# Attention and expert kernel on eight cores: whole-array jobs in even slots, weighted values of two units in odd ones

## The chip, the cores and the metric

The kernel runs on all 8 cores of one Trainium2 chip. Each core takes one element of the batch (x of 256 x 128, context of 1601 x 128) and the whole of the weights; the cores exchange nothing. The metric is the device time in microseconds of the slowest core.

## The reference

Per core: a gated cross attention with 16 heads of 64, then a gated mixture of a shared expert and 7 routed ones, of which each token takes two.

```python
def xattn(inputs_q, inputs_kv, Wq, bq, Wk, bk, Wv, bv, Wo, bo):
    q = einsum('bsd,dhf->bshf', inputs_q, Wq) + bq        # 256 x 16 x 64
    k = einsum('bsd,dhf->bshf', inputs_kv, Wk) + bk       # 1601 x 16 x 64
    v = einsum('bsd,dhf->bshf', inputs_kv, Wv) + bv
    q = q / sqrt(64)
    probs = softmax(einsum('bqhf,bkhf->bhqk', q, k), axis=-1)
    return einsum('bqhf,hfd->bqd', einsum('bhqk,bkhf->bqhf', probs, v), Wo) + bo

def expert(x, wg, wu, wd):                                # hidden size 352
    return silu(x @ wg) * (x @ wu) @ wd

x = x + tanh(g_xattn) * xattn(layernorm(x), ctx, ...)
x = x + tanh(g_ffn) * (shared expert + top 2 of 7 experts by sigmoid scores, weighted)(layernorm(x))
```

## The kernel before

There is one core program with an instruction list for each engine, written out by hand, and semaphores between them. Three stages follow each other: a prologue (layer norm, transposes, the first keys, values and row maxima), a loop over attention, and the experts.

**Attention.** The heads go in 8 pairs j; the two heads of a pair lie in the two halves of the 128 partitions. The 1601 keys are 13 tiles of 128 (the last has 65), taken in 7 units u of two tiles (the last of one). A slot (j, u) is one turn of the loop on each engine. In it TensorE writes the scores of unit (j, u) with keys on the partitions: `scores` (L987 a product of ones and the row maxima, L993 the keys against the queries in three passes of split fp32r parts). ScalarE takes their exponentials into `probs`, a ring of four units (`exponentials`, L484). Ahead of that, TensorE computes the scores of a later unit with queries on the partitions, for the row maxima alone: `maxima` (L963). VectorE reduces them (`unit_maximum`, L622), and per pair takes the row maximum (L631), which TensorE transposes (`transpose_maxima`, L972) and VectorE copies into `mrow` (`maximum_rows`, L635). The probabilities go against the values in `weighted_values` (L1011) into the PSUM bank PV: stationary operand 128 x 64, so that two matmuls with outputs in different partition halves stand side by side in the array. POOL adds the units' probabilities up (`add_probabilities`, L395, L398, L401; `fold_probabilities`, L406), TensorE sums them over the partitions (`sum_probabilities`, L1022), VectorE takes the reciprocal and the product with the gate (`denominators`, L640, L644). ScalarE copies PV to SBUF (`copy_o`, L489), TensorE multiplies it by Wo (`project`, L1031), and VectorE adds the four results, each scaled, to x (`accumulate`, L654). For the last pair VectorE does POOL's additions (L679, L682, L685, L691).

**Jobs of the whole array.** Key groups K(j, c), 512 context rows (66 in the last), value groups V (two tiles), queries q, all by `split3` (L897), the transposed maxima mT, the sums and the projection run as matmuls over all of the array. ScalarE writes the high part of each key, query or expert (`keys_hi` L464, `queries_hi` L459, `expert_hi` L496 and L497), VectorE the low part (`keys_lo` L615, `queries_lo` L609, `expert_lo` L670 and L671), and the bank is free after that; values are copied by ScalarE alone (L470).

**What sets the order.** `small_jobs`, `keys_in`, `maxima_in`, `value_group` and the list FIRST say what stands in which slot. `bank_order` deals the jobs out in that order over two rings of PSUM banks: R (5 banks) for scores and maxima, one bank per head, and W (2 banks) for the rest. A job waits for the job that had its bank one ring earlier (`freed_by`). EXPERT_IN says in which slots an expert's weights are split. Maxima run one slot ahead (unit (j+1, u+1) in slot (j, u)), weighted values one unit behind.

Of the kernel before, what the change touches and what calls it, by code (L numbers as in the profile page):

```python
# [74 lines left out]
def small_jobs(j, u):

    jobs = []
    if keys_in(j, u):
# [12 lines left out]

FIRST = ["xnT", "bias", ("ctx", 0), ("q", 0), ("ctx", 1), ("K", 0, 0), ("ctx", 2), ("K", 0, 1), ("ctx", 3),
         ("M", 0, 0), ("M", 0, 1), ("K", 0, 2), ("M", 0, 2), ("M", 0, 3), ("K", 0, 3), ("M", 0, 4), ("V", 0, 0), ("M", 0, 5),
         ("V", 0, 1), ("M", 0, 6), ("V", 0, 2), ("q", 1), ("V", 0, 3), ("K", 1, 0), ("V", 0, 4), ("mT", 0), ("V", 0, 5),
         ("M", 1, 0), ("V", 0, 6)]

def bank_order():

# [1116 lines left out]
```

## Time and profile before

| | |
|---|---|
| time, median of 3 runs | 253.17 us (253.15 to 253.57) |
| the profiled execution | 253.4 us |
| its span, slowest core (core 4) | 251.6 us |
| spans of the cores | 249.2 to 251.6 us |
| TensorE matmul / weight load | 240.0 us (95%) / 185.3 us (74%) |
| VectorE / ScalarE / POOL busy | 174.4 (69%) / 129.1 (51%) / 128.8 us (51%) |
| first scores begin, on core 4 | 32.46 us |
| layer norm behind the attention begins | 216.62 us |

Times in a row are microseconds from the span's start. Matmuls overlap, and the end of one is modelled, so that the distance between starts tells more than a duration. An fp32 matmul stands as two records. "idle before" is the engine's idle time just ahead of the row, with what ended it. In the chain of waits each piece follows the piece that released it.

### The profile page before, as it was taken

Reading aid. Unit: us, or ns where it says so; the run is one execution under the profiler, and the core shown is the slowest. Engines: PE = TensorE matmul, PEld = TensorE weight load, DVE = VectorE, ACT = ScalarE, POOL = GpSimd, SP = SyncE. Lnnn points to the kernel's source line nnn. Section 1 sums busy time; section 2 is a strip of 40 time slices with the busy share of each in tenths; the row PEclk is TensorE's granted clock in tenths of the full one; section 3 lists DMA queues with packets and bytes.
Section 4 is the critical chain, followed back from the end, with each engine's and each line's share of the span. In section 5 each row is a group of like instructions: output and inputs, shape, how many; then the busy total and the mean of one; then the engine's idle time right before and its main releaser. Section 6 shows DMA issues by size and latency. Waiting matters only on the chain.

```text
span 251.6 us, 5536 instructions; the slowest of 8 cores (249.2 to 251.6 us)
## 1 busy us (share of the span) xinstructions
PE 240.0 (95%) x2099; PEld 185.3 (74%) x2099; DVE 174.4 (69%) x340; ACT 129.1 (51%) x258; POOL 128.8 (51%) x92
## 2 busy tenths in 40 slices
PE   4978899999999999999999999999999998999994
PEld 4847677767776877777677776877676765899994
DVE  2388375356748696889597959896894166559875
ACT  2342475446354646664765566455634534066663
POOL 4496017689877465765757475667659400100000
PEclk9995999999999999999999999999999999799999
DMA  5990000000007003030311032000000000000000
GB/s 161 207 200 5 3 1 3 0 4 0 4 0 173 1 3 86 7 84 0 86 42 47 4 86 66 22 3 0 3 0 3 0 4 0 3 0 1 3 0 23
DMA packets 11369, 8.41 MB, mean 33 GB/s; under 512 B 1534, under 2 KB 10960, under 8 KB 11344
## 3 DMA queue, kind: packets, MB, share of 16 engines
q1 hardware_dynamic: 11024, 7.92, 13.3%
q8 instruction: 18, 0.29, 0.5%
q10 hardware_dynamic: 320, 0.14, 0.2%
q14 instruction: 7, 0.06, 0.1%
HBM read 7.92 MB, written 0.13 MB: 32 GB/s over the span
## 4 chain that ended last, share of the span: by engine, by line
PE 91%; DVE 5%; ACT 1%; DMA 1%; issue 1%; POOL 0%; DVEq 0%; ACTq 0%
PE PV L1011 20%; PE W L897 19%; PE R L993 14%; PE R L987 9%; PE R L1137 6%; PE R L963 5%; PE W L1031 3%; PE W L1022 3%; PE PV L1042 2%; PE PV L1169 2%; PE W L1169 1%; PE W L972 1%; DMA x<-in_x 1%; DVE cmax L622 1%; PE W L1137 1%; DVE kT L615 1%
## 5 line engine op out<-in xcount | busy, mean ns | idle before, releaser
L484 ACT ACTIVATE probs<-R 128x512 f32<-128x512 f32 (+1 forms) x112 | 57.3, 564 | 76.9 <-PE R L993 65.5
L622 DVE TENSOR_REDUCE cmax<-R 128x2 f32<-128x512 f32 (+1 forms) x112 | 65.4, 627 | 28.3 <-PE R L963 28.3
L398 POOL TENSOR_TENSOR den<-den,probs 128x1024 f32<-128x1024 f32 x28 | 66.6, 2377 | 33.2 <-ACT probs L484 32.3
L1011 PE MATMUL PV<-probs,vs 128*64 128x256 f32 (+1 forms) x416 | 57.0, 393 | 0.1
L993 PE MATMUL R<-qT,kT 64*128 64x256 f32 (+1 forms) x624 | 45.8, 276 | 0.0
L993 PEld LDWEIGHTS R<-qT,kT 64*128 64x128 f32 (+1 forms) x624 | 43.7, 181 | 2.0
L1011 PEld LDWEIGHTS PV<-probs,vs 128*64 128x64 f32 (+1 forms) x416 | 25.0, 136 | 18.0 <-ACT probs L484 6.2
L395 POOL TENSOR_TENSOR den<-probs 128x1024 f32<-128x1024 f32 x7 | 16.6, 2371 | 27.8 <-ACT probs L484 27.8
L897 PE MATMUL W<-ctxT,wk_s 128*128 128x512 f32 (+1 forms) x96 | 27.9, 400 | 0.0
L615 DVE SCALAR_TENSOR_TENSOR kT<-W,bcol,kT 128x512 fp32r<-128x512 f32 (+1 forms) x32 | 20.2, 630 | 10.7 <-ACT kT L464 10.7
L897 PE MATMUL W<-wv_s,ctxT 128*128 128x256 f32 (+1 forms) x156 | 26.7, 308 | 0.3 <-ACT vs L470 0.3
L987 PE MATMUL R<-mrow,ones_r 64*128 64x512 f32 (+1 forms) x112 | 26.6, 470 | 0.4 <-issue 0.4
L987 PEld LDWEIGHTS R<-mrow,ones_r 64*128 64x128 f32 (+1 forms) x112 | 10.1, 175 | 21.8 <-issue 14.1
L963 PE MATMUL R<-kT,qT 64*128 64x256 f32 (+1 forms) x224 | 23.2, 285 | 2.2 <-DVE cmax L622 1.6
L897 PEld LDWEIGHTS W<-wv_s,ctxT 128*128 128x128 f32 (+1 forms) x156 | 21.8, 200 | 1.8 <-ACT vs L470 0.7
L470 ACT ACTIVATE vs<-W 128x512 f32<-128x512 f32 (+1 forms) x28 | 15.8, 566 | 12.2 <-PE W L897 11.9
L464 ACT ACTIVATE kT<-W,bcol 128x512 fp32r<-128x512 f32 (+1 forms) x32 | 19.1, 596 | 4.7 <-PE W L897 4.6
L963 PEld LDWEIGHTS R<-kT,qT 64*128 64x128 f32 x224 | 17.9, 191 | 3.8 <-DVE cmax L622 2.1
L897 PEld LDWEIGHTS W<-ctxT,wk_s 128*128 128x128 f32 x96 | 15.3, 193 | 4.6
L1137 PE MATMUL R<-xnT,w_spare 128*128 128x256 f32 (+1 forms) x102 | 13.2, 279 | 0.0
L670 DVE TENSOR_TENSOR w_spare<-w_raw,w_spare 128x960 fp32r<-128x960 f32 x7 | 13.1, 1874 | 0.0
L406 POOL TENSOR_TENSOR den<-den 128x512 f32<-128x512 f32 x7 | 12.8, 1831 | 0.5
(136 smaller groups left out, 287.8 us busy)
## 6 DMA issues: line engine op xcount, KB each, us to landing
w_raw<-in_L_ffn_routed_gate SPq DMA_DIRECT2D x7, 176.0 KB, 2.5
w_raw<-in_L_ffn_routed_up SPq DMA_DIRECT2D x7, 176.0 KB, 2.4
wo<-in_L_xattn_Wo SPq DMA_DIRECT2D x2, 512.0 KB, 11.8
w_raw<-in_L_ffn_routed_down SPq DMA_DIRECT2D x14, 64.0 KB, 2.4
ctx_raw<-in_ctx SPq DMA_DIRECT2D x3, 256.0 KB, 3.8
wq_raw<-in_L_xattn_Wq SPq DMA_DIRECT2D x1, 448.0 KB, 7.3
wk_raw<-in_L_xattn_Wk SPq DMA_DIRECT2D x1, 448.0 KB, 8.5
wv_raw<-in_L_xattn_Wv SPq DMA_DIRECT2D x1, 384.0 KB, 9.6
```

Of the source, the lines that this page charges most:

```text
L395: pool.tensor_tensor(den[:, j % 2], probs[:, (U - 1) % RING], probs[:, U % RING], ALU.add).then_inc(den_added, 1)
L398: pool.tensor_tensor(den[:, j % 2], den[:, j % 2], probs[:, U % RING], ALU.add).then_inc(den_added, 1)
L464: act.activation(kT[:, j % 2, 0, at:at + n], w_bank(("K", j, c))[:, 0:n], ACT.Identity, bias=bcol[:, BK + j:BK + j + 1]).then_inc(k_hi, 1)
L484: act.activation(probs[0:n, U % RING, h, 0:m * SQ], r_bank(("S", j, u, h))[0:n, 0:m * SQ], ACT.Exp).then_inc(exp_done, 1)
L615: dve.scalar_tensor_tensor(kT[:, j % 2, 1, at:at + n], w_bank(("K", j, c))[:, 0:n], bcol[:, BK + j:BK + j + 1], kT[:, j % 2, 0, at:at + n] ...
L622: dve.tensor_reduce(cmax[:, j % 2, :, h, u], r_bank(("M", j, u, h)).rearrange("p (t k) -> p t k", t=QT)[:, :, 0:w], AX.X, ALU.max).then_in ...
L897: last = pe.matmul(o, stationary(s), moving(m), start=start and i == 0, stop=stop and i == 2)
L963: last = pe.matmul(banks[h][:, t * SQ:t * SQ + n], qT[rows, j % 3, 0, t * P:(t + 1) * P], kT[rows, j % 2, 0, at:at + n], start=True, stop= ...
L987: pe.matmul(banks[h][0:w, 0:m * SQ], ones_r[rows, 0:w], mrow[rows, j % 2, 0:m * SQ], start=True, stop=False, skip_group_check=True)
L993: last = pe.matmul(banks[h][0:w, i * SQ:(i + 1) * SQ], kT[rows, j % 2, s, at:at + w], qT[rows, j % 3, r, :], start=False, stop=(s, r) == P ...
L1011: last = pe.matmul(PV[side * DH:(side + 1) * DH, h * SQ:(h + 1) * SQ], vs[0:w, q % 2, kt, a, :], probs[0:w, U % RING, h, i * SQ:(i + 1) * ...
L1137: last = pe.matmul(o[0:n, :], expert(e)[:, s, part * HID + at:part * HID + at + n], xnT[:, m, :], start=(i == 0), stop=(i == 2))
```

## The change

- **Slots alternate** (`whole`). In slots with 7j + u even stand the jobs of the whole array and no weighted values; in the others the weighted values of the two units before and no jobs of the whole array (`values_after`; in an even pair, unit 6 of the pair before stays in slot 0). So a slot of an even pair differs from that of an odd one, and `keys_in`, `queries_in`, `rows_in`, `sums_in`, `project_in` and VALUES_IN are new tables.
- **Maxima** run two slots ahead. R has 4 banks instead of 5, W has 3 instead of 2. One exponential and one reduction treat both heads' banks at once.
- **Values by heads.** Head 0 goes to partitions 0 to 63 of PV and head 1 to 64 to 127, in 256 columns. So the projection of a pair is one matmul per query tile over both heads (2 instead of 4), and Wo lies with two heads on the partitions. The sums of the probabilities come with a stationary operand of ones 64 wide, so that they stand on all 64 partitions of each head. VectorE takes the reciprocal of that 128 x 256 block, multiplies it by the gate and the copied values (`normalise_values`), and only then does the projection run; one addition to x follows. In pair 7 the fold and the last addition are left to TensorE.
- **Prologue.** The context is transposed first, the filling transposes are gone, value groups stand between the maxima, and K(1, 1) and M(1, 1) come into it. The experts are split in other slots.
- The experts' stage takes other banks; its instructions are the same.

```diff
-FILL = (3, 3, 3)
-NR_BANKS, NW_BANKS = 5, 2
+NR_BANKS, NW_BANKS = 4, 3
-EXPERT_IN = {(j, u): 2 * (j - 2) + (u == 5) for j in range(2, 6) for u in (2, 5)}
+EXPERT_IN = {at: e for e, at in enumerate(((2, 3), (3, 3), (4, 3), (5, 3), (6, 2), (6, 5), (7, 1), (7, 3)))}
-VALUES_IN = ((1, 3, 4, 6), (3, 4, 6))
+VALUES_IN = ((0, 2, 4, 6), (1, 1, 5))
+def whole(j, u):
+    return (NU * j + u) % 2 == 0
...
+def keys_in(j, u):
+    e = 1 - j % 2
+    at = {1 - e: [(j + 1, 2)], 3 - e: [(j + 1, 3), (j + 2, 0)], (6 if e else 5): [(j + 2, 1)]}.get(u, [])
+    return [(jj, c) for jj, c in at if jj < NP]
+def sums_in(j, u):
+    return j - 1 if u == (2 if j % 2 else 3) and j else None
+def project_in(j, u):
+    return j - 1 if u == (3 if j % 2 else 4) and j else None
+def values_after(j, u):
+    if not whole(j, u):
+        units = [NU * j + u - 2, NU * j + u - 1]
+    else:
+        units = [NU * j - 1] if u == 0 else []
+    units = [(U // NU, U % NU) for U in units if U >= 0]
+    return [at for at in units if not (u == 1 and at[0] == j - 1)]
...
 exponentials:
-                act.activation(probs[0:n, U % RING, h, 0:m * SQ], r_bank(("S", j, u, h))[0:n, 0:m * SQ], ACT.Exp).then_inc(exp_done, 1)
+            act.activation(probs[0:n, U % RING, :, 0:m * SQ], r_banks(("S", j, u))[0:n, :, 0:m * SQ], ACT.Exp).then_inc(exp_done, 1)
 copy_o:
-            act.activation(o_sb[:, j % 2, :], PV[:, :], ACT.Copy).then_inc(o_copied, 1)
+            act.activation(o_raw[:, :], PV[:, 0:SQ], ACT.Copy).then_inc(o_copied, 1)
...
-        def denominators(j):
+        def normalise_values(j):
             dve.wait_ge(den_ps, j + 1)
-            dve.reciprocal(drec[:, :], w_bank(("den", j))[:, 0:2 * 2 * QT:2]).then_inc(den_read, 1)
+            dve.reciprocal(rden[:, :], w_bank(("den", j))[:, 0:SQ]).then_inc(den_read, 1)
...
-            dve.tensor_scalar(rden[:, j % 2, :], drec[:, :], tg[:, 0:1], None, ALU.mult).then_inc(rden_ready, 1)
+            dve.scalar_tensor_tensor(o_sb[:, j % 2, :], PV[:, 0:SQ] if j == NP - 1 else o_raw[:, :], tg[:, 0:1], rden[:, :],
+                                     ALU.mult, ALU.mult).then_inc(o_norm, 1)
...
+            for i in range(m):
+                for h in range(2):
+                    last = pe.matmul(PV[half_rows(h), 0:SQ], vs[0:w, q % 2, t0 + i, 2 * (j % 2) + h, :],
+                                     probs[0:w, U % RING, h, i * SQ:(i + 1) * SQ], start=(t0 + i == 0), stop=(t0 + i == KT - 1),
+                                     skip_group_check=True)
...
         def project(j):
             bank = w_for(("o", j))
-            pe.wait_ge(o_copied, j + 1)
+            pe.wait_ge(o_norm, j + 1)
-            for i in range(2 * QT):
-                h = i // QT
-                last = pe.matmul(bank[:, i * D:(i + 1) * D], o_sb[:, j % 2, i * P:(i + 1) * P], wo2[:, 2 * j + h, :], start=True, stop=True)
+            for t in range(QT):
+                last = pe.matmul(bank[:, t * D:(t + 1) * D], o_sb[:, j % 2, t * P:(t + 1) * P], wo2[:, j, :], start=True, stop=True)
```

How the instructions move on TensorE, in pair 4, slots 2 and 3. Before (L987, L993 scores, L963 maxima, L897 keys and values, L1022 sums, L1031 projection, L1011 weighted values):

```order
L987 MATMUL R<-mrow,ones_r 128x512 x2
L993 MATMUL R<-qT,kT 128x256 x12
L963 MATMUL R<-kT,qT 128x256 x4
L1022 MATMUL W<-ones,den 128x2 x4
L1031 MATMUL W<-wo,o_sb 128x128 x4
L1011 MATMUL PV<-probs,vs 64x256 x4
L987 MATMUL R<-mrow,ones_r 128x512 x2
L993 MATMUL R<-qT,kT 128x256 x12
L963 MATMUL R<-kT,qT 128x256 x4
L897 MATMUL W<-ctxT,wk_s 128x66 x3
L897 MATMUL W<-wv_s,ctxT 128x256 x6
L1011 MATMUL PV<-probs,vs 64x256 x4
```

After, an odd pair, slots 2 and 3 (L1033, L1039 scores, L1009 maxima, L943 keys, queries and values, L1055 weighted values, L1066 sums, L1091 projection):

```order
L1033 MATMUL R<-mrow,ones_r 128x512 x2
L1039 MATMUL R<-qT,kT 128x256 x12
L1009 MATMUL R<-kT,qT 128x256 x4
L1055 MATMUL PV<-probs,vs 64x256 x8
L1066 MATMUL W<-den,ones 64x256 x2
L1033 MATMUL R<-mrow,ones_r 128x512 x2
L1039 MATMUL R<-qT,kT 128x256 x12
L1009 MATMUL R<-kT,qT 128x256 x4
L943 MATMUL W<-ctxT,wk_s 128x66 x3
L943 MATMUL W<-xnT,wq_s 128x256 x3
L943 MATMUL W<-ctxT,wk_s 128x512 x3
L1091 MATMUL W<-wo2,o_sb 128x128 x2
```

The weighted values stand double in the one slot and not at all in the other; the projection stands three W jobs behind the 66-column key group, whose bank it takes, and a slot behind the sums.

On VectorE after the change, pair 6, slots 3 and 4 (L664 reduction, L721 and L722 an expert's low part, L685 reciprocal, L696 product, L673 row maximum, L705 addition to x):

```order
L664 TENSOR_REDUCE cmax<-R 128x2x2
L721 TENSOR_TENSOR w_spare<-w_raw,w_spare 128x960
L722 TENSOR_TENSOR w_spare<-w_raw,w_spare 96x128
L685 RECIPROCAL rden<-W 128x256
L696 SCALAR_TENSOR_TENSOR o_sb<-o_raw,tg,rden 128x256
L664 TENSOR_REDUCE cmax<-R 128x2x2
L673 TENSOR_REDUCE nmax<-cmax 128x2 x2
L705 TENSOR_TENSOR x<-W,x 128x256
```

The reciprocal and the product stand ahead of their slot's reduction, and here behind an expert; before, `denominators` stood behind the reduction and nothing on TensorE waited for it.

## Rows read from the trace of the kernel before

**Rows 1.** The page, part 4: the chain that ended last, by engine.
```profile
PE 91%; DVE 5%; ACT 1%; DMA 1%; issue 1%; POOL 0%; DVEq 0%; ACTq 0%
```

**Rows 2.** The chain from 90 to 130 us: start us, us, engine, tensor, line.
```profile
101.41 0.70 PE W L897 x6
...
104.49 0.90 PE W L897 x3
105.39 0.58 PE PV L1011 x4
...
110.64 0.98 PE W L1022 x8
111.62 1.00 PE W L1031 x8
112.62 1.01 PE PV L1011 x8
...
118.72 1.26 PE W L897 x9
```

**Rows 3.** Timeline of two slots, 109 to 118 us: start us, us, engine, line, operation.
```profile
109.19 0.50 PE L987 MATMUL R<-mrow,ones_r 64*128 64x512 f32 x2
...
110.23 0.41 PE L963 MATMUL R<-kT,qT 64*128 64x256 f32 x4
110.50 1.08 ACT L484 ACTIVATE probs<-R 128x512 f32<-128x512 f32 x2 [1.53 <-PE R L993]
...
110.66 1.29 DVE L622 TENSOR_REDUCE cmax<-R 128x2 f32<-128x512 f32 x2 [0.90 <-PE R L963]
...
111.67 2.37 POOL L398 TENSOR_TENSOR den<-den,probs 128x1024 f32<-128x1024 f32 x1 [0.90 <-ACT probs L484]
...
112.08 1.98 DVE L644 TENSOR_SCALAR rden<-drec,tg 128x4 f32<-128x4 f32 x1
```

**Rows 4.** Timeline from 208 to 218 us, the tail of attention.
```profile
209.70 0.33 PE L987 MATMUL R<-mrow,ones_r 64*65 64x256 f32 x2
...
216.62 0.48 DVE L583 BATCH_NORM_STATS2 stats<-x 128x6 f32<-128x128 f32 x2
```

**Rows 5.** Timeline from 24 to 33 us, the end of the prologue.
```profile
24.71 1.65 PE L897 MATMUL W<-wv_s,ctxT 128*128 128x256 f32 x6
...
25.35 0.24 DVE L631 TENSOR_REDUCE nmax<-cmax 128x2 f32<-128x14 f32 x2
...
30.46 0.44 PE L972 MATMUL W<-ident,nmax 128*128 128x128 f32 x2 [0.77 <-DVE kT L615]
...
32.46 0.50 PE L987 MATMUL R<-mrow,ones_r 64*128 64x512 f32 x2
```

**Rows 6.** The page, part 2: granted clock in tenths, 40 slices of 6.3 us.
```profile
PEclk9995999999999999999999999999999999799999
```

**Rows 7.** Single lines of VectorE: ns min/median/max, first and last start, form.
```profile
L804 DVE RECIPROCAL top<-top x1: 153/153/153, 230.2 to 230.2; 128x2 f32<-128x2 f32 x1
...
L774 DVE RECIPROCAL route<-route x1: 240/240/240, 224.6 to 224.6; 128x14 f32<-128x14 f32 x1
...
L644 DVE TENSOR_SCALAR rden<-drec,tg x8: 229/1974/1996, 63.4 to 214.2; 128x4 f32<-128x4 f32 x8
```

**Rows 8.** Groups by form on VectorE: busy us, mean ns, idle before.
```profile
L682 DVE TENSOR_TENSOR den<-den,probs 128x1024 f32<-128x1024 f32 x4 | 4.9, 1223 | 2.9 <-ACT probs L484 2.9
```

**Rows 9.** Timeline from 174 to 180 us: an expert beside POOL's fold.
```profile
175.47 1.15 DVE L670 TENSOR_TENSOR w_spare<-w_raw,w_spare 128x960 fp32r<-128x960 f32 x1
175.52 2.24 POOL L406 TENSOR_TENSOR den<-den 128x512 f32<-128x512 f32 x1
...
176.54 1.38 DVE L671 TENSOR_TENSOR w_spare<-w_raw,w_spare 96x128 fp32r<-96x128 f32 x1
```

**Rows 10.** Stretch of the loop: busy us of PE, PEld, DVE, ACT, POOL; clock, DMA, GB/s.
```profile
25.20:213.80 188.60, 186.06 (x1736) 136.08 (x1735) 133.10 (x225) 102.15 (x198) 112.06 (x58) 1.00 0.10 25
```

More of the change, by code:

```diff
@@ new lines, in sums_in, with full_jobs @@
+def sums_in(j, u):
[9 more added lines that the diff above has]
+    return [at for at in units if not (u == 1 and at[0] == j - 1)]
+def full_jobs(j, u):
+    jobs = [] if rows_in(j, u) is None else [("mT", rows_in(j, u))]
+    keys = keys_in(j, u)
+    jobs += [("K", *at) for at in keys[:1]]
+    if queries_in(j, u) is not None:
+        jobs.append(("q", queries_in(j, u)))
+    jobs += [("K", *at) for at in keys[1:]]
+    jobs += [("V", *at) for at in value_groups(j, u)]
+    if project_in(j, u) is not None:
+        jobs.append(("o", project_in(j, u)))
@@ L106, in bank_order @@
                 jobs.append(("M", *maxima_in(j, u)))
-            jobs += small_jobs(j, u)
+            jobs += full_jobs(j, u)
+            if sums_in(j, u) is not None:
+                jobs.append(("den", sums_in(j, u)))
     jobs += [("den", NP - 1), ("o", NP - 1)]
@@ L295, in _ @@
         load_ctx(0)
-        for a in range(2):
-            sp.dma_start(brow[2 * NP:2 * NP + H, a * DH:(a + 1) * DH], bv).then_inc(bias_loaded, 16)
+        sp.dma_start(brow[BV:NB, :], bv.rearrange("(j a) f -> j (a f)", a=2)).then_inc(bias_loaded, 16)
         load_ctx(1)
@@ L364, in value_bias_row @@
             pool.wait_ge(wv_split, 2)
-            for a in range(2):
-                rows, heads = slice(a * DH, (a + 1) * DH), slice(a * H // 2, (a + 1) * H // 2)
-                cols = slice(BV + heads.start, BV + heads.stop)
-                steps[0] += 1
-                pool.tensor_tensor(bvw[rows, :, :], wo2[rows, heads, :], bcol[rows, cols].unsqueeze(2).to_broadcast([DH, H // 2, D]),
-                                   ALU.mult).then_inc(pool_step, 1)
-                pool.wait_ge(pool_step, steps[0])
-            half = H // 4
+            steps[0] += 1
+            pool.tensor_tensor(bvw[:, :, :], wo2[:, :, :], bcol[:, BV:NB].unsqueeze(2).to_broadcast([P, NP, D]), ALU.mult).then_inc(pool_step, 1)
+            pool.wait_ge(pool_step, steps[0])
+            half = NP // 2
             while half:
@@ L710, in _ @@
         keys_lo(0, 3)
-        for u in range(4, NU):
-            unit_maximum(0, u)
+        unit_maximum(0, 4)
+        unit_maximum(0, 5)
+        unit_maximum(0, 6)
         row_maximum(0)
         queries_lo(1)
+        maximum_rows(0)
         keys_lo(1, 0)
-        maximum_rows(0)
         unit_maximum(1, 0)
+        keys_lo(1, 1)
+        unit_maximum(1, 1)
         for j in range(NP):
@@ L722, in _ @@
                     add_last_probabilities(u - 1)
-                if u == NU - 1 and j + 1 < NP:
+                if project_in(j, u) is not None:
+                    normalise_values(j - 1)
+                if rows_in(j, u) is not None:
                     maximum_rows(j + 1)
@@ L1065, in _ @@
         maxima(0, 1)
+        values(0, 1)
         keys(0, 2)
         maxima(0, 2)
+        values(0, 2)
         maxima(0, 3)
@@ L1125, in logits @@
                         pe.wait_ge(xn2_lo, 1)
-                    last = pe.matmul(W[:, 1, t * NE:(t + 1) * NE], xnT[:, m, t * P:(t + 1) * P], wr[:, s, :], start=(i == 0), stop=(i == 2))
+                    last = pe.matmul(W[:, 2, t * NE:(t + 1) * NE], xnT[:, m, t * P:(t + 1) * P], wr[:, s, :], start=(i == 0), stop=(i == 2))
             last.then_inc(logit_ps, 1)
```

278 lines of the change are left out of this document (139 added, 139 removed), and 3 rows, old and new, of the table FIRST.

## The prediction

> **What bounds the kernel now.** I read the spans of the cores first, then the chain of work that ended last, the timeline by slot, and the groups of instructions with their durations. The spans of the cores agree within 1% (249.2 to 251.6), so core 4, the slowest, stands for all. In the chain TensorE carries 91% [rows 1]. Between head pairs it carries everything: each piece in [rows 2] begins where another TensorE piece ends. So, in the loop, TensorE work removed is time removed, until another engine's wait takes its place. The profiled execution took 253.4 us for a span of 251.6; the median of the runs is 253.17. The sum below starts from 253.4.
>
> **How a slot is made up.** I take the start of the first maxima-row product (L987, 109.19) as a slot's zero. From [rows 3]: the maxima matmuls start at 1.04, the exponentials at 1.31 and end at 2.39, VectorE's reductions run from 1.47 to 2.76, POOL's addition from 2.48 to 4.85. From the chain [rows 2]: eight weighted-value matmuls cost 1.01 and four 0.58, so four cost 0.43 and 0.15 is the price of entering this shape of matmul. Nine whole-array matmuls of 256 columns cost 1.26 where they enter; six cost 0.70 behind another whole-array job, which makes nine 1.05: entry 0.21.
>
> **The change on TensorE, part by part.**
> Jobs that use the whole array stand in 47 slots now and in 26 afterwards. 21 entries less at 0.21, the sums of probabilities a little less (0.98 for eight at 0.11): 4.3 us. The weighted values are entered in 55 places now and in 31 afterwards: 24 x 0.15 = 3.6. Sums of probabilities and projection cost 0.98 + 1.00 per head pair [rows 2]; afterwards the sums are one tile pair like the weighted values, 0.43, and the projection half as many matmuls, 0.45: 1.10 less in 7 pairs, 7.7. A key group and a maxima group leave the loop for the prologue: 0.9 [rows 2], and 0.2 for four matmuls that stand in pairs of 0.12: 1.1. Together 16.7 off the loop. The tail: now 6.9 from the last unit's first row to the statistics (209.70 to 216.62 [rows 4]). Afterwards 0.5 scores, 1.9 two units, 0.85 the first part of the sums, 0.43 the last unit, 0.43 its sum, 0.15 latency, reciprocal 2.0 (below), product 0.45, projection 0.6, addition 0.45, less 0.85 for a unit that only moved from the slot before: 6.9. I put +0.2 for the order of the last additions.
>
> **Prologue.** Now scores begin at 32.46, 6.9 us after the row maxima are ready at 25.59 [rows 5]: value groups, a query and a key group still stand on TensorE, and the transposed maxima wait 0.77 for VectorE's key work. Before that TensorE had waited for VectorE's maxima, and in the fourth slice of the span, 18.9 to 25.2, the granted clock is 5 tenths, its lower level of 1.2 GHz [rows 6]: six value matmuls take 1.65 there [rows 5] against 0.70 to 0.9 in the loop. Afterwards value groups fill those gaps. I add up VectorE's list: six reduction pairs of 1.2, a small one (0.5) and two key parts (0.7, 0.2) behind the second key group's low part, which could end at 15.0 (15.66 now), give row maxima at about 24.0; then come a query part, the maxima rows, a key part and one reduction (0.4 + 0.65 + 0.7 + 1.2), whose banks the first scores need: 27. TensorE's own list ends at 26 at full clock and 29.5 if it halves again. I take 28.5: **-4.0** (ends -2.0 and -5.5).
>
> **What VectorE now puts in TensorE's way.** The projection no longer takes ScalarE's copy; it waits for the reciprocal and a product on VectorE. The trace has no reciprocal of 256 elements. 128x2 took 153 ns, 128x14 240 [rows 7]: 7.25 ns an element, so 256 take 2.0 us. The ends are 0.4 (at an addition's slope, 1223 ns for 1024 elements [rows 8], and 0.1 fixed) and 2.3 (the two rows apart by 10 ns more). I take 2.0, from the same instruction, however short. 
>
> The sum of probabilities ends with its slot, so the reciprocal runs from 0.11 to 2.11 of the next one and the product from 2.16 to 2.6. POOL's addition starts at 2.48 [rows 3]. What meets it waits: the small product at 112.08 took 1.98 where it takes 0.23 without POOL, and ended with POOL's addition [rows 3, 7]; an expert's 960-column difference took 1.15, POOL asked meanwhile and got in ahead of the 128-column tail, which took 1.38 [rows 9] (a ninth of the work, I take 0.3 alone). The reductions from PSUM do not wait. The new product has all its inputs in SBUF. The trace shows no such form beside POOL. The Trainium skill (SBUF — State Buffer, Who interferes with whom) states that an instruction with two SBUF inputs contends with a GpSimd instruction that reads SBUF, and that whoever issues first holds the pair. By that rule the product may wait, and the 1.0 of pair 1 and 0.4 of pair 6 below hang on it; without it they fall away. Taking the product to wait as the rows' forms do, it is ahead of POOL by 0.3 us in most slots.
>
> The waits this makes on TensorE, slot by slot:
> - Odd pairs 1, 3, 5: the projection needs the PSUM bank of the 66-column key group, three W jobs back, and that is read only after reciprocal, product and the unit's reduction (2.6 + 1.2 + 0.28 = 4.0). TensorE is there at 2.8. 3 x 1.2 = 3.6.
> - Even pairs 2, 4: TensorE is there at 2.0, the product ends at 2.63: 2 x 0.65 = 1.3. In pairs 0, 2, 4 a value group waits 0.3 for the same small key bank: 0.9.
> - Pair 1: POOL still works off the bias row after pair 0, so the product meets an addition: 1.0.
> - Pair 6: a splitting of expert weights stands in the slot ahead of the reciprocal. Begun at 2.65 beside POOL, it ends at 6.3, the slot at 3.7; the reciprocal ends 4.6 into the next slot, the product meets POOL and ends at 5.4; TensorE is there at 1.3. 4.1; and two short slots wait for exponentials and maxima rows, 0.5 each: 5.1.
> - Pair 7: an addition of 1.22 [rows 8], an expert (1.4) and another addition go ahead of the reciprocal: it ends 3.7 into its slot, the product at 4.1, TensorE is there at 1.0: 3.1; 0.3 more for the last addition.
> - Pairs 3, 5: the tail of the expert's difference waits for POOL to 5.8, maxima rows and one reduction follow, and the next maxima need that bank 0.8 before it is free: 1.6.
> - Pairs 2, 4: the same with less slack, 2.9 each if POOL takes the port ahead of the tail, 0.3 if not; the margin is 0.3 us. I count half: 2.9.
>
> Sum 19.8. The cover of all these instructions is now the slack of VectorE, which never made TensorE wait in the loop (TensorE is busy 186.1 of the 188.6 us from 25.2 to 213.8 [rows 10]). It is gone because reciprocal, reduction and expert stand in one or two slots. Costed at nothing: the exponentials as one instruction (1.08 for two now; the next scores need their banks no sooner than 2.4), VectorE's total (0.2 + 2.0 goes per pair [rows 3] and four small additions, 2.0 + 0.45 + 0.45 comes), the loads of Wo and biases (landed long before their use), and the FFN, whose instructions only change banks.
>
> **Sum:** 253.4 - 16.7 + 0.2 - 4.0 + 19.8 = 252.7; the median of the runs stands 0.2 lower, so **252.5 us**. A large saving given back almost whole.
>
> **Rivals.**
> (a) *The waits are shorter than I add them and the saving stays.* For it: VectorE is busy 133 of 189 us in the loop [rows 10], and no wait on it in the loop today. It needs a reciprocal well under 2 us, or experts that find POOL idle: waits of about 9 us: 241.5.
> (b) *The product loses the race for the port.* With a reciprocal of over 2.3 us, or a late sum, it waits from 2.4 to 4.85 in pairs 1 to 5, behind it reduction and key part. 4 pairs x 2.7, as pair 1 is counted: +10.8, 263. This decides from a reciprocal of 2.3 us on, and is the case on the slow side. The rule of the eight repeats would put it exactly at that edge.
> (c) *The long waits cost clock as well.* Behind the waits at the end of the loop the granted clock is 7 tenths in the slice from 213.8 [rows 6], a loss of 0.3 x 6.3 = 1.9 us. The stalls of over 3 us in pairs 6 and 7 may bring two such stretches: +3.8, 256.
> (d) *Entries into a shape are not what costs.* Then only 7.7 + 1.1 leave the loop: +7.9, 260. Against it: 0.21 and 0.15 recur in every slot.
>
> **How the numbers follow.** A measurement of this kernel tells about 0.2% (0.5 us) from no change. My case 0.48, its own range 247 to 258: its centre is only 0.7 below the time of now, so it gives faster 0.26, same 0.08, slower 0.14. (a) 0.20, faster. (b) 0.15 slower. (c) 0.12: slower 0.10, same 0.02. (d) 0.05: slower 0.04, faster 0.01. Faster 0.47, same 0.10, slower 0.43. The range 242 to 263 takes in most of (a) and (b).
>
> **What the changed profile would show.** Right: scores start near 28.5; the reciprocal near 2.0 us; in the odd pairs TensorE waits 1.2 us ahead of the projection, in pair 6 about 4 and in pair 7 about 3, each for VectorE; expert tails of 1.4 to 2.7 us; slots without a wait 3.7 and 2.4 long; weighted values of two units at 1.87. Wrong: a reciprocal under 1 us; the product beside POOL at 0.45; TensorE's idle time in the loop below 10 us or above 30; two units at 2.02.

## The result, and the profile after

The changed kernel takes 269.83 us (median of 4 runs, 267.75 to 274.53) against 253.37 (253.15 to 253.67) for the kernel before on the same chip: ratio 1.0645, 95% interval 1.0558 to 1.0731. It is slower, and lies outside the range of the prediction. The mean over cores and runs went from 249.8 to 265.0. Some executions of a kernel run slower, with the cores of one die at a lower granted clock: the ratios here and below leave them out, the times and means take in all, and the profiled execution is such a one (medians of the two dies 265.1 and 262.1 us), so that I read it on core 4 of the faster die.

The cores agree less than in the profile before (249.2 to 251.6 us). The view of the cores, changed kernel, gives span and granted clock:

```profile
core 0: 266.9 us, clock 0.949
...
core 4: 261.6 us, clock 0.967
...
core 6: 261.0 us, clock 0.974
core 7: 266.2 us, clock 0.955
```

The page of core 0, parts 1, 2 and 4:

```profile
PE 233.0 (87%) x2034; PEld 181.8 (68%) x2034; DVE 171.2 (64%) x258; ACT 124.3 (47%) x201; POOL 125.4 (47%) x91
...
PEclk9958999999999999999999989999979959799999
...
PE 72%; DVE 14%; issue 6%; DMA 3%; ACT 2%; SPq 1%; POOL 1%; DVEq 0%; ACTq 0%
```

TensorE has 72% of the chain where it had 91% [rows 1]; VectorE has 14%. Behind 190 us the clock row has three low slices, where [rows 6] has one. I read the rest on core 4, as before. Its waits on TensorE (engine line, waited for: us in total, times, longest):

```profile
PE R L1009 <- DVE cmax L664: 7.5, 6, 2.4
PE W L1091 <- issue: 7.4, 4, 3.9
PE W L1091 <- DVE kT L657: 2.6, 3, 0.9
PE W L1091 <- DVE rden L685: 2.5, 1, 2.5
```

L1091 is the projection, L1009 the maxima. "issue" is what the chain calls idle time whose semaphore it can't place; here it is the product on VectorE, as the timeline of pair 6, slots 3 and 4, shows:

```profile
184.66 2.38 POOL L434 TENSOR_TENSOR den<-den,probs 128x1024 f32<-128x1024 f32 x1
184.82 3.24 DVE L721 TENSOR_TENSOR w_spare<-w_raw,w_spare 128x960 fp32r<-128x960 f32 x1
...
187.99 0.28 DVE L722 TENSOR_TENSOR w_spare<-w_raw,w_spare 96x128 fp32r<-96x128 f32 x1
188.19 1.74 DVE L685 RECIPROCAL rden<-W 128x256 f32<-128x256 f32 x1
...
190.06 0.86 DVE L696 SCALAR_TENSOR_TENSOR o_sb<-o_raw,tg,rden 128x256 f32<-128x256 f32 x1
...
190.99 0.93 PEld L1091 LDWEIGHTS W<-wo,o_sb 128*128 128x128 f32 x4 [3.95 <-issue]
```

The expert's difference, 1.15 where POOL is idle, takes 3.24 beside its addition; reciprocal and product queue behind it, and TensorE stands 3.9 us. The second costly place is the end of pair 4:

```profile
142.33 2.40 POOL L434 TENSOR_TENSOR den<-den,probs 128x1024 f32<-128x1024 f32 x1 [0.83 <-ACT probs L520]
142.44 2.44 DVE L722 TENSOR_TENSOR w_spare<-w_raw,w_spare 96x128 fp32r<-96x128 f32 x1
...
144.80 1.21 DVE L664 TENSOR_REDUCE cmax<-R 128x4 f32<-128x1024 f32 x1
...
146.12 0.80 PE L1009 MATMUL R<-kT,qT 64*128 64x256 f32 x4 [2.35 <-DVE cmax L664]
```

The tail of an expert's difference, 128 columns (0.28 alone, above), is issued 0.1 behind POOL's addition and takes as long as it; the reduction behind it frees the bank that TensorE wants. Behind such waits the clock falls to half. Busy time by stretch, core 4 (start:end, length, busy PE, PEld, DVE, ACT, POOL, PEclk, DMA):

```profile
142.00:146.00 4.00, 1.77 (x20) 0.91 (x16) 4.00 (x3) 0.85 (x2) 3.49 (x2) 1.00 0.03 8
146.00:149.40 3.40, 3.29 (x13) 2.81 (x14) 1.84 (x3) 0.55 (x1) 1.43 (x2) 0.50 0.48 152
186.00:190.40 4.40, 1.16 (x18) 1.00 (x16) 4.27 (x4) 1.02 (x1) 3.14 (x2) 1.00 0.25 72
190.40:197.20 6.80, 6.18 (x33) 4.31 (x34) 1.53 (x5) 2.11 (x3) 1.92 (x2) 0.50 0.11 33
```

Ahead of the fall TensorE was busy for 1.8 of 4.0 us and for 1.2 of 4.4 us, and it comes back at half of the full clock, 1.2 GHz.

The loop as a whole, from the first scores to the last unit's, before and after on core 4 (same columns):

```profile
32.46:209.70 177.24, 176.79 (x1670) 129.08 (x1670) 127.83 (x216) 97.21 (x189) 112.06 (x58) 1.00 0.10 26
```

```profile
27.28:216.90 189.62, 170.37 (x1598) 127.38 (x1600) 125.46 (x145) 91.28 (x131) 108.46 (x57) 0.96 0.08 24
```

TensorE stood idle for 0.45 us of it before and for 19.25 after, and its busy time fell by only 6.4. The idle time is 19.2 to 19.3 us on each of the eight cores. What differs from core to core is the start of the first scores (27.3 to 32.8 us) and how much of the loop runs at half clock: 6.7 us on core 6, where the loop takes 186.6, and 19.6 on core 7, where it takes 192.5.

### The profile page after: what moved, and what is told of

The parts are those of the page before. It is cut to its first block, busy times and chain, and to the rows that moved or that the text cites. A ratio compares the mean times of both kernels' runs of the same rounds, so it can differ in the third digit from the quotient of the medians.

```text
span 266.9 us, 5336 instructions; the slowest of 8 cores (261.0 to 266.9 us)
## 1 busy us (share of the span) xinstructions
PE 233.0 (87%) x2034; PEld 181.8 (68%) x2034; DVE 171.2 (64%) x258; ACT 124.3 (47%) x201; POOL 125.4 (47%) x91
## 4 chain that ended last, share of the span: by engine, by line
PE 72%; DVE 14%; issue 6%; DMA 3%; ACT 2%; SPq 1%; POOL 1%; DVEq 0%; ACTq 0%
PE PV L1055 16%; PE W L943 15%; PE R L1039 11%; PE R L1033 7%; PE R L1009 5%; PE R L1199 4%; DVE cmax L664 4%; DMA wv_raw<-in_L_xattn_Wv 3%; DVE rden L685 3%; PE W L1091 2%; DVE w_spare L722 2%; PE W L1199 2%; PE PV L1102 2%; PE PV L1231 2%; PE W L1231 1%
## 5 line engine op out<-in xcount | busy, mean ns | idle before, releaser
L520 ACT ACTIVATE probs<-R 128x1024 f32<-128x1024 f32 (+1 forms) x56 | 53.8, 963 | 86.6 <-PE R L1039 73.2
L664 DVE TENSOR_REDUCE cmax<-R 128x4 f32<-128x1024 f32 (+1 forms) x56 | 61.7, 1108 | 36.7 <-PE R L1009 36.6
L434 POOL TENSOR_TENSOR den<-den,probs 128x1024 f32<-128x1024 f32 x28 | 67.8, 2421 | 30.4 <-ACT probs L520 29.2
L1055 PE MATMUL PV<-probs,vs 128*64 128x256 f32 (+1 forms) x416 | 53.5, 395 | 0.0
L1039 PE MATMUL R<-qT,kT 64*128 64x256 f32 (+1 forms) x624 | 47.3, 282 | 0.0
L1039 PEld LDWEIGHTS R<-qT,kT 64*128 64x128 f32 (+1 forms) x624 | 45.6, 187 | 2.0
L1055 PEld LDWEIGHTS PV<-probs,vs 128*64 128x64 f32 (+1 forms) x416 | 27.7, 140 | 15.7 <-issue 2.1
L431 POOL TENSOR_TENSOR den<-probs 128x1024 f32<-128x1024 f32 x7 | 16.7, 2389 | 41.5 <-ACT probs L520 41.5
L1009 PE MATMUL R<-kT,qT 64*128 64x256 f32 (+1 forms) x224 | 24.0, 292 | 8.0 <-DVE cmax L664 7.0
L1033 PE MATMUL R<-mrow,ones_r 64*128 64x512 f32 (+1 forms) x112 | 27.3, 482 | 3.3 <-DVE cmax L664 1.2
L943 PE MATMUL W<-ctxT,wk_s 128*128 128x512 f32 (+1 forms) x96 | 28.1, 404 | 0.0
L943 PE MATMUL W<-wv_s,ctxT 128*128 128x256 f32 (+1 forms) x156 | 25.6, 306 | 2.5 <-POOL wv_s L391 2.4
L943 PEld LDWEIGHTS W<-wv_s,ctxT 128*128 128x128 f32 (+1 forms) x156 | 22.6, 202 | 6.2 <-POOL wv_s L391 2.6
L1009 PEld LDWEIGHTS R<-kT,qT 64*128 64x128 f32 x224 | 18.1, 191 | 11.6 <-DVE cmax L664 8.4
L1033 PEld LDWEIGHTS R<-mrow,ones_r 64*128 64x128 f32 (+1 forms) x112 | 10.5, 181 | 18.6 <-issue 9.1
L685 DVE RECIPROCAL rden<-W 128x256 f32<-128x256 f32 x8 | 14.0, 1754 | 7.1 <-PE W L1066 5.0
L943 PEld LDWEIGHTS W<-ctxT,wk_s 128*128 128x128 f32 x96 | 16.1, 201 | 3.5 <-DVE qT L651 0.3
L1091 PE MATMUL W<-wo,o_sb 128*128 128x128 f32 x32 | 6.4, 332 | 12.5 <-issue 7.4
L1091 PEld LDWEIGHTS W<-wo,o_sb 128*128 128x128 f32 x32 | 4.9, 218 | 14.8 <-issue 8.0
## 6 DMA issues: line engine op xcount, KB each, us to landing
ctx_raw<-in_ctx SPq DMA_DIRECT2D x3, 256.0 KB, 5.2
wo<-in_L_xattn_Wo SPq DMA_DIRECT2D x2, 256.0 KB, 8.0
```

The source lines that it names most:

```text
L431: pool.tensor_tensor(den[:, j % 2], probs[:, (U - 1) % RING], probs[:, U % RING], ALU.add).then_inc(den_added, 1)
L434: pool.tensor_tensor(den[:, j % 2], den[:, j % 2], probs[:, U % RING], ALU.add).then_inc(den_added, 1)
L520: act.activation(probs[0:n, U % RING, :, 0:m * SQ], r_banks(("S", j, u))[0:n, :, 0:m * SQ], ACT.Exp).then_inc(exp_done, 1)
L664: dve.tensor_reduce(cmax[:, j % 2, :, :, u].rearrange("p t h -> p h t"), r_banks(("M", j, u)).rearrange("p h (t k) -> p h t k", t=QT)[:, : ...
L685: dve.reciprocal(rden[:, :], w_bank(("den", j))[:, 0:SQ]).then_inc(den_read, 1)
L943: last = pe.matmul(o, stationary(s), moving(m), start=start and i == 0, stop=stop and i == 2)
```

## The experiments

The base is the changed kernel unless said otherwise. "Mean core" is the mean of the eight spans over all runs of a kernel. From one execution to the next it varies by 0.2 to 2.6 us, in the changed kernel by 3.0; the time, which is that of the slowest core, varies by 1 to 6, in the changed kernel by 6.8. The kernel before, run again beside each group of experiments, stands at 253.2 to 253.6, its mean core at 249.5 to 249.9; the changed kernel was not run again. e14 has no interval. One of e12's ten executions took 274.2 us; without it its mean core is 248.5.

| kernel | time, us | ratio to before, 95% | mean core |
|---|---|---|---|
| changed | 269.8 | 1.056 to 1.073 | 265.0 |
| e1 experts moved | 275.1 | 1.079 to 1.092 | 270.4 |
| e2 short reciprocal | 262.6 | 1.029 to 1.043 | 257.7 |
| e3 filling | 267.8 | 1.044 to 1.063 | 260.5 |
| e4 first values later | 267.4 | 1.051 to 1.061 | 262.6 |
| e5 one unit a slot | 268.3 | 1.057 to 1.069 | 263.9 |
| e6 projection later | 260.7 | 1.026 to 1.035 | 256.0 |
| e7 one instruction | 262.1 | 1.026 to 1.038 | 256.8 |
| e8 experts, other slots | 263.2 | 1.037 to 1.043 | 259.1 |
| e9 five edits | 246.7 | 0.965 to 0.974 | 242.3 |
| e10 POOL short | 257.7 | 1.014 to 1.026 | 252.5 |
| e11 before, one instruction | 253.5 | 0.997 to 1.001 | 249.8 |
| e12 e9, early projection | 252.8 | 0.990 to 0.996 | 249.4 |
| e13 e9, experts last | 243.1 | 0.956 to 0.967 | 239.3 |
| e14 e9, sums and projection doubled | 252.0 | | 246.8 |
| e15 e9, no filling | 246.8 | 0.970 to 0.980 | 242.3 |

The intervals of e3, e4 and e5 overlap that of the changed kernel. By the mean core of single executions e3 (259.2 to 261.5) stands apart from it (263.5 to 266.5), e4 (261.0 to 263.6) barely, and e5 (263.4 to 264.2) does not.

**e1.** `EXPERT_IN = ((2, 0), (2, 4), (3, 3), (3, 5), (4, 0), (4, 4), (5, 3), (5, 5))`

> The eight splittings of expert weights stand in pairs 2 to 5 alone, in slots whose VectorE part has no reciprocal (low parts in slots 1 and 5 of the even pairs, 4 and 6 of the odd ones); all else as changed. Theory 1 (expert parts beside POOL's additions, ahead of the reciprocal or of a reduction, make the long waits): the wait ahead of the projection in pair 6 falls from 3.9 to under 1 us, that in pair 7 from 2.9 to about 1.5, slot 6 of pair 4 from 6.7 to about 3.7, and the half-clock stretches behind them go: 257 us, 12 to 13 below the changed kernel. Rival (the reciprocal alone makes the waits, whatever stands beside it): waits of over 2 us stay in pairs 6 and 7, the clock falls behind them as before, and the time stays at 266 or more.

Both at once. Where the experts left, the waits went: pair 6 takes 19.9 us for 25.4, pair 7 to the statistics 23.1 for 25.8. But slot 2 of pairs 2 and 4 grew from 3.9 to 8.5. Timeline of pair 2, slots 1 and 2:

```profile
85.17 3.17 DVE L721 TENSOR_TENSOR w_first<-w_raw,w_first 128x960 fp32r<-128x960 f32 x1
...
87.58 2.96 POOL L434 TENSOR_TENSOR den<-den,probs 128x1024 f32<-128x1024 f32 x1 [0.26 <-ACT probs L520]
...
88.27 2.42 DVE L722 TENSOR_TENSOR w_first<-w_raw,w_first 96x128 fp32r<-96x128 f32 x1
90.61 1.21 DVE L664 TENSOR_REDUCE cmax<-R 128x4 f32<-128x1024 f32 x1
...
92.07 1.58 PE L943 MATMUL W<-wv_s,ctxT 128*128 128x256 f32 x6 [3.98 <-DVE kT L657]
```

One expert met two additions of POOL's, and the small key part waited behind it. TensorE's idle time in the loop rose from 19.3 to 23.4 us. So the theory held for where the waits were, and failed as a forecast of the kernel: the new slots had work on VectorE that TensorE awaits too.

**e2.** `dve.reciprocal(rden[:, 0:16], ...)`

> The reciprocal takes 16 columns in place of 256 and the product repeats them: left out is the right division of the values by their sums; the work of all other instructions is the same. If the reciprocal's 1.75 us stands on TensorE's path in pairs 1, 3, 5 (waits of 0.9), in pairs 6 and 7 and in the tail (1.55 each), about 8 us go, with one half-clock stretch perhaps 10: 260 to 262 us. If the expert parts and the port are all (theory 1 alone), only the tail's 1.5 goes: 268.

262.6, mean core 7.3 lower: the wait of 0.9 in the odd pairs goes and pair 7 shrinks; pair 6 keeps its slot of 6.3, and slot 6 of pairs 2 and 4 takes 6.2 to 7.3. The reciprocal is about half of the loss, not all.

**e3.**
```diff
 def project(j):
+    for _ in range({5: 20, 6: 15, 7: 13}.get(j, 0)):
+        pe.transpose(bank[:, 0:P], ident[:, :], ident[:, :])
```

> TensorE transposes into the projection's own bank while it waits for the product: 20 times in pair 6, 15 in pair 7, 13 in the tail. The waits stay. Theory 2 (the waits cost their length and then a half-clock stretch): the stretches behind pairs 6, 7 and the tail go, that behind slot 6 of pair 4 stays; the slots behind the waits come down to their full-clock length (slot 5 of pair 6 from 5.4 to about 3.0, slot 4 of pair 7 from 4.2 to 3.0, the head of the last stage by 1.5): 263 to 265 us. Rival (TensorE at half clock was waiting for others anyway): the clock row is whole and the time stays within 1 us of 269.

Mean core 4.5 lower, with VectorE's pieces as late as before; the time is only 2.0 lower, at 267.8 between the forecast and the rival. On core 4 slot 5 of pair 6 is 3.0 for 5.4 and slot 4 of pair 7 3.0 for 4.2. The clock is a price of its own. The profiled execution still has 6.6 us at half clock in the loop, on the mean of the cores, for 13.4: the edit fills no wait in slot 6 of pairs 2 and 4.

**e4.** In the prologue V(0, 0) goes behind M(0, 1).

> In the prologue the first value group stands behind the second key group, the last context transposes and two groups of maxima, in place of ahead of them. Theory 3 (TensorE waits in program order for Wv's load on the cores where it lands late, is slowed to half clock behind that wait, and the slowest core sets the time): first scores at 27 to 29 us on all cores, none at 32, and the median 3 to 4 us lower: 266. Rival (the late cores are late by the clock or by VectorE's list, not by that wait): first scores still spread from 27 to 33, the time within 1 us of 269.

First scores at 26.0 to 30.2 us (27.3 to 32.8 for the changed kernel), the time 2.4 lower. In the changed kernel TensorE stood 2.4 us on core 0 for the first value weights (their splitting began at 11.7; here it begins at 10.4) and worked at half clock from 12.4 to 22.6. The late starts are not gone, as the theory wanted: core 1 starts at 30.2 here, and in e9 and e12, which have this edit too, core 5 starts at 32.4 and 32.9. There TensorE waited 5.1 and 4.0 us for the loads of the context. What makes a core late stays open in part.

**e5.** `values_after` gives one unit in every slot, as before.

> The weighted values go back to one unit in every slot; all else as changed. If entering this shape costs 0.15 us each time, 24 entries more make 3.6 us: 273. Rival (entries cost nothing, or the even spread of the values gives VectorE time where TensorE waits for it): within 1 us of 269, or below it; then the slots without waits are no longer in sum than those of the changed kernel.

Not slower: 268.3. Yet the entries cost what was expected. In pairs 2 and 3, with the same 14 units and six entries more, TensorE is busy for 46.40 us, against 45.39 in the changed kernel: 0.17 an entry for the 0.15 expected. It is given back in waits: slot 6 of pairs 2 and 4 is 3.8 for 5.3 to 6.7, as VectorE's work falls into longer slots there. Slot 4 of pair 6 grew, from 6.3 to 10.8; TensorE's idle time in the loop fell all the same, from 19.3 to 16.6 us on the mean of the cores. Core 4, e5 and then the changed kernel:

```profile
80.25:129.14 48.89, 46.40 (x435) 33.67 (x433) 33.48 (x41) 25.24 (x37) 30.55 (x18) 1.00 0.13 37
```

```profile
73.07:122.94 49.87, 45.39 (x435) 34.07 (x434) 35.83 (x41) 25.34 (x37) 30.62 (x19) 1.00 0.13 36
```

**e6.**
```diff
+def normalise_in(j, u):
+    return j - 1 if u == (3 if j % 2 else 4) and j else None
 def project_in(j, u):
-    return j - 1 if u == (3 if j % 2 else 4) and j else None
+    return j - 1 if u == (5 if j % 2 else 6) and j else None
```

> The reciprocal stays first in its slot, but the product goes behind that slot's reduction and key parts, and the projection two slots further on (slot 6 of an even pair, 5 of an odd one). Theory 4 (it is the place of the projection right behind its reciprocal that makes TensorE wait, not VectorE's total): no wait ahead of the projection in pairs 1 to 6, slot 5 of pair 6 back to 3.0, less clock lost: 257 us. Rival (VectorE is late there whatever TensorE asks of it): the waits move on to the maxima and the key parts behind the expert in pairs 4 and 6, and the time stays at 265 or more.

260.7, for the 257 expected. The waits of pairs 6 and 7 went (19.2 for 25.4; 21.7 for 25.8 to the statistics), but slot 6 of pairs 2 and 4 takes 8.1: the product now stands right ahead of the expert, and both parts of the expert lose a race (3.4 and 2.4 us). Half the rival's case came true.

**e7.**
```diff
-dve.tensor_tensor(w[:, 1, full], w_raw[:, k, full], w[:, 0, full].bitcast(F32), ALU.subtract)
-dve.tensor_tensor(w[0:n, 1, tail], w_raw[0:n, k, tail], w[0:n, 0, tail].bitcast(F32), ALU.subtract).then_inc(we_lo, 1)
+dve.tensor_tensor(w[:, 1, :], w_raw[:, k, :], w[:, 0, :].bitcast(F32), ALU.subtract).then_inc(we_lo, 1)
```

> An expert's high part and its low part are one instruction each (128x1088) in place of two (128x960 and 96x128); 32 rows are zeroed once for it. Theory 1a (each VectorE instruction with both inputs in SBUF can wait for one whole addition of POOL's, so the short tail costs up to 2.4 us): low parts take at most 3.6 us where the two took up to 5.6, slot 6 of pair 4 comes down from 6.7 to 5.3 or less and the half-clock stretch there goes; the wait in pair 6 stays, since there the long instruction is what waits: 265 to 267 us. Rival (the bytes count, not the instructions): no change, 269.

ScalarE's two copies are joined as well, and 32 rows are zeroed in the prologue. 262.1, mean core 8.2 lower, about twice what was expected; TensorE's idle time in the loop is 13.6 us for 19.3. Slot 6 of pairs 2 and 4 is 3.0. Timeline of pair 4 as above:

```profile
138.78 2.36 DVE L728 TENSOR_TENSOR w_spare<-w_raw,w_spare 128x1088 fp32r<-128x1088 f32 x1
...
140.84 2.52 POOL L435 TENSOR_TENSOR den<-den,probs 128x1024 f32<-128x1024 f32 x1 [0.84 <-ACT probs L526]
141.06 1.21 DVE L671 TENSOR_REDUCE cmax<-R 128x4 f32<-128x1024 f32 x1
```

There is no second instruction to be caught, and the reduction starts in time. **e11** is the same edit in the kernel before.

> The kernel before, with an expert's parts as one instruction each. Its tail instruction waits for POOL too, but no TensorE wait hangs on VectorE in its loop: within 0.5 us of the kernel before. Rival (hidden VectorE time counts there too): 2 us or more faster.

253.5, no difference. The same instruction is worth nothing or 8 us, depending on who waits behind it.

**e8.** `EXPERT_IN = ((2, 3), (3, 3), (3, 5), (4, 3), (5, 3), (5, 5), (6, 3), (6, 5))`

> Low parts of the experts in slots (2,4), (3,4), (3,6), (4,4), (5,4), (5,6), (6,4), (6,6): never in the slot ahead of a reciprocal, and none in pair 7. From the kernel with the splittings moved, whose pairs 6 and 7 had none: pair 6 took 19.9 there against 25.4, pair 7 to the statistics 23.1 against 25.8. Theory 1: the wait ahead of the projection in pair 6 is under 1 us and that in pair 7 1.8; slots 6 of pairs 2 and 4 stay at 5.3 to 6.9: 262 us. Rival (expert parts cost TensorE the same wherever they stand, as in slots 2 of pairs 2 and 4 of that kernel): some other slot grows by 4 us, 267 or more.

263.2, as expected: pair 6 at 20.7, slot 3 of pair 7 at 3.6 for 5.0; only slot 6 of pair 6 is longer, by 0.85.

**e10.** `pool.tensor_tensor(den[:, j % 2, :, 0:16], ...)`

> The changed kernel, with POOL's additions of units 2 to 5 cut to 16 of 512 columns: left out is most of the sum of probabilities. Port theory (VectorE is slow in these slots because its instructions wait for POOL's): low parts at 1.15 and 0.28, product at 0.48; slots 6 of pairs 2 and 4 at 3.0; the wait ahead of the projection of pair 6 falls from 3.9 to 1.3; that of pair 7, where POOL is idle anyway, stays at 2.9, and those of the odd pairs at 0.9: 255 to 257 us. Rival (VectorE's own work is too long for those slots): slots 6 of pairs 2 and 4 stay over 4, the wait of pair 6 over 3, 265.

257.7. Timeline of pair 6 again; the expert's parts are short and TensorE's wait with them:

```profile
178.50 1.15 DVE L721 TENSOR_TENSOR w_spare<-w_raw,w_spare 128x960 fp32r<-128x960 f32 x1
...
179.57 0.28 DVE L722 TENSOR_TENSOR w_spare<-w_raw,w_spare 96x128 fp32r<-96x128 f32 x1
179.77 1.75 DVE L685 RECIPROCAL rden<-W 128x256 f32<-128x256 f32 x1
...
181.65 0.49 DVE L696 SCALAR_TENSOR_TENSOR o_sb<-o_raw,tg,rden 128x256 f32<-128x256 f32 x1
```

Slots 6 of pairs 2 and 4 are 2.6, slot 4 of pair 6 3.4 for 6.3; pair 7, where POOL is idle, is as it was. TensorE's idle time in the loop is 11.0 us for 19.3. So 12.6 of the mean core's 15.2 hang on POOL's additions, clock included.

**e9** joins e4, e6, e7, e8 and e3's filling of the tail; **e12** is e9 without e6.

> Five edits at once on the changed kernel: product and projection later, expert parts as one instruction, the expert slots of the fifth, eighth kernel (none ahead of a reciprocal, none in pair 7), the first value group later, and 13 transposes of filling ahead of the last projection. Slots from the kernels that had each: first scores 28; pairs 0 to 7 at 21.9, 23.3, 22.9, 22.3, 22.9, 22.3, 19.8 and 21.5 to the statistics, 204.9; the last stage 35 and 1.8 around the span: 242 us with no half-clock stretch, 244 with two. If the waits are additive by slot as theory 1 has it, it is 4% below the kernel before. Rival (each wait taken away only brings the next one up): 250 or more.

> As the kernel with the five edits, but product and projection where the change puts them. By the slots: pairs 1, 3, 5 at 23.9 (0.9 each of wait ahead of the projection, and up to 0.7 more), pairs 2 and 4 at 23.15, pair 6 at 20.7, pair 7 at 23 to the statistics: 247 to 249 us, 5 above the other. Rival (late projection only moves the waits): the two within 1 us.

246.7, for 242 to 244 expected, and the first kernel below the one before. Core 4 has its statistics at 207.06 (204.9 forecast) and no half-clock stretch until its end; the slowest core stands 3 us above the mean. Late projection is worth about 6 here: the rival that waits only move holds for e6 alone, not where the expert is one instruction.

**e13.** In e9: `EXPERT_IN = ((2, 5), (3, 3), (3, 5), (4, 5), (5, 3), (5, 5), (6, 3), (6, 5))`

> The kernel with the five edits, but the two experts of the even pairs 2 and 4 are split one and a half slots later: low part behind everything else of slot 6. In that kernel their low part (3.5 us beside POOL) stood ahead of the reduction that slot 6's maxima wait for (1.0 us of wait each). Theory 1 (it is what stands ahead of an awaited VectorE piece that counts): slots 6 of pairs 2 and 4 go from 4.3 to 3.3, slots 0 of pairs 3 and 5 stay at 2.8, 2 us less, 244.5. Rival (the low part only blocks the next reduction instead): slots 0 and 1 of the odd pairs grow by 1 each or more, no gain.

243.1 us, ratio 0.961: slots 6 of pairs 2 and 4 at 3.06 for 4.34, slot 1 of pairs 3 and 5 0.2 longer. This beats both kernels, the one before by 4%.

**e14.** In e9, twice over: the loops of `sum_probabilities` and `project`.

> The kernel with the five edits, with the sums of probabilities and the projection of pairs 0 to 6 written twice over in the same banks (nothing else changes, and the result is the same). The prediction took 0.43 for the one and 0.45 for the other per pair, against 0.98 and 1.00 in the kernel before. If that is their price, 7 pairs grow by 0.88 less the entries, 0.6 to 0.9 each: 4 to 6 us more than that kernel, 251 to 253. Rival (they hide in waits, so their saving was never on the path): under 2 us more.

4.6 on the mean core. On core 4 each slot with doubled sums grows by 0.43 or 0.44, and each with a doubled projection by 0.44 to 0.47 in pairs 2, 3, 4, 5 and 7: their prices were 0.43 and 0.45. In slot 5 of pair 1 and slot 6 of pair 6 the doubled projection adds nothing, as it hides in a wait. So the sums are on the path, and five of seven projections.

**e15.** e9 without the filling.

> The kernel with the five edits, without the 13 transposes ahead of the last projection. TensorE then stands idle for 2.5 us there. Theory 2: the clock falls to half for one stretch of 3.4 us at the head of the last stage and the time is 1.5 to 2 us longer, 248.5. Rival (one wait of 2.5 us does not lower it, it takes the earlier ones too): same time, no stretch.

Half of each came true. A stretch at half clock came on 4 of 8 cores, and those took 36.1 to 36.3 us from the statistics to the end, the other four 35.0. So a single wait of 2.5 us may or may not lower the clock, and where it does it costs 1.2. That is 0.6 on the mean core, too little to stand out from its scatter, and neither time nor mean core moved. Why the clock falls on some cores and not on others stays open.

## Why the prediction was wrong

Forecast 252.5, measured 269.8. I take its steps in turn, on core 4 or on the mean of the cores of the profiled execution. There the mean span rose by 13.1 us (250.8 to 263.9) where the prediction has 0.7 less: 13.8 are missing.

**TensorE's saving, 16.7: too large by 5.3.** Pairs 2 and 3 at full clock, the kernel before and then e13 (same columns as above); the changed kernel's own row stands at e5:

```profile
78.44:103.05 24.61, 24.61 (x229) 18.37 (x229) 18.30 (x32) 14.66 (x28) 14.87 (x11) 1.00 0.19 46
103.05:126.68 23.63, 23.63 (x222) 17.18 (x220) 19.64 (x33) 13.83 (x27) 15.05 (x8) 1.00 0.18 46
```

```profile
74.74:97.26 22.52, 22.18 (x216) 17.09 (x215) 12.72 (x17) 12.75 (x18) 15.46 (x12) 1.00 0.15 32
97.26:119.81 22.55, 22.55 (x221) 17.01 (x221) 17.88 (x24) 13.26 (x19) 14.83 (x8) 1.00 0.18 49
```

48.24 busy against 45.39 in the changed kernel: 1.43 a pair for 2.09 predicted, 5.3 short over eight. In e13, whose projections come later, it is 44.73: 1.75 a pair, 2.7 short over eight. Sums and projection had their price (e14), and so had the entries of the weighted values (e5). By subtraction the oversized term is the 4.3 for the entries of the whole-array jobs: about 1.2 of it is there in e13 (1.75 less 1.10 and 0.51, eight times), and none in the changed kernel. No run tests that entry by itself.

**The waits, 19.8: right in sum, and not in every part.** Against 0.4 us before, TensorE stood idle in the loop for 19.3 on every core. By pair on core 4: 0.9 in pair 0 (0.3 predicted), 0.9 in pair 1 (2.2), 3.4 in pairs 3 and 5 (4.0), 5.5 in pairs 2 and 4 (4.8), 5.6 in pair 6 (5.1), 2.9 in pair 7 (3.4). The projection waited 0.9 in the odd pairs for 1.2, 3.9 in pair 6 for 4.1, 2.9 in pair 7 for 3.1; the reciprocal took 1.75 for 2.0. The 1.0 of pair 1 did not come: its product met no addition. "I count half" was wrong: the tail lost the race for the port in both pairs 2 and 4, on every core, with 2.4 us of wait in slot 6 of each. That is 4.7 for the 2.9 in the sum, and e7 and e10 show the cause. A margin as thin as 0.3 us should have been counted whole. That these misses cancel is luck.

**The clock is the step that failed worst.** The sum has nothing for it; it was put among the rivals at 0.12 and 3.8 us. It was no alternative to the waits but their consequence. On the mean of the cores 13.4 us of the loop ran at half clock. With the same waits, pairs 2 and 3 took 49.9 us on core 4 and 51.4 on core 5, which had one such stretch of 3.4 us in them: 1.5 a stretch. An estimate from that is 6 us in the loop. The last stage took 36.2 us for 34.9 before, 1.3 more, and e3, which fills the wait ahead of it, has 35.0. e3 gave 4.5 of this back at the same waits. The clock should have stood in the sum, as the trace before had such a stretch behind its only long wait [rows 4, 6]. Core 5's row of those pairs, to be set beside core 4's at e5:

```profile
75.50:126.87 51.37, 46.89 (x435) 35.30 (x433) 35.91 (x41) 25.36 (x37) 30.61 (x19) 0.97 0.12 35
```

**The tail:** 8.6 us measured from the last unit's first row product (216.89) to the statistics (225.46). The prediction's 7.1 leaves out 0.85 for a unit that moved there, so its figure for the same stretch is 7.95: 0.6 short on core 4, 0.8 on the mean of the cores.

**The prologue, -4.0:** first scores come 2.6 earlier on the mean of the cores (32.0 to 29.4), but at 32.8 on core 0, the slowest. Core 0 needs from there to the statistics 197.8 us and core 4 198.2, so that all of core 0's lateness against core 4 arises in the prologue. What the prediction left out is that the new order waits for loads that land at a different time on each core, by 0 to 2.4 us for the first value weights; e4 took away that wait, and others stayed.

In sum: 5.3 for the saving, 6.0 and 1.3 for the clock, 1.4 for the prologue, 0.8 for the tail, less 0.9 for the waits, make 13.9 of 13.8 on the mean of the cores. Of the other 3.5 us of the missing 17.3, 2.2 come because the slowest core stands 3.0 above the mean and not 0.8; the rest is mostly that the median of the runs is longer than the profiled execution (268.7). Rival (a) failed: the waits were as long as added. Rival (b) did not come, as the product took 0.48 in seven of eight pairs: only in pair 6 did it meet POOL, as the sum had it. Rival (c) came at about twice its price. Of (d) two thirds came.

The Trainium skill (SBUF — State Buffer, Who interferes with whom) says that the instruction that issues first holds the port pair. The trace agrees: the tail issued 0.1 behind an addition took 2.44 for 0.28, and the difference in front of POOL made that wait in its turn (2.96 for 2.4 in e1). The estimate from the Trainium skill (VectorE: DVE Perf Modes, First, the fixed hardware budget) made a reciprocal of 2.3 us; 1.75 was measured, and the measurement decides. Between the 2 columns of [rows 7] and these 256 an element took 6.3 ns, where the two short rows had given 7.25.

## What to carry to other kernels

When an edit puts VectorE's result on TensorE's path, list every VectorE instruction with both inputs in SBUF that stands ahead of it, and charge each with one whole POOL addition, whatever its own size; one joined instruction beat a long and a short one here (e7), and the place to put it is behind the last awaited piece of a slot (e13). A wait of TensorE's costs its length and may cost clock behind it, so add both. Where all cores must finish, judge an edit by the mean core as well as by the slowest: the first scatters less, and the second is what is paid.

## What the hardware did that I had not expected

- An instruction of 96x128 elements cost 2.44 us, nearly nine times its own 0.28, and joining it to its neighbour gave 8.2 us of mean core time.
- The same program ran from 261.0 to 266.9 us on the eight cores of one execution, though TensorE's waits in the loop were the same on all to 0.1 us, and the races for the port had the same end. The start of the first scores and the stretches at half clock make the difference.
- An order with fewer long waits held the full clock in the loop on all eight cores of e9's profiled execution. The mean granted clock was 0.995 in e9, 0.982 in the kernel before and 0.960 in the changed one.
- A stretch of 3.4 us at half clock cost 1.5 us in the loop and 1.2 in the last stage, and the eight cores of one execution had from 6.7 to 19.6 us of it in the loop.
